# Moving ScalarE's gate copies, source normalisations and gate Silu within the scan stage of a selective-scan block

## The diff under test

On ScalarE, the copy of gate tile 0 goes behind the next decay in unit 12, and that of gate tile 2 from the start of unit 13 to its middle, ahead of softplus. The four source normalisations of a token tile each, all in unit 12 before, are spread over units 12 and 13, and the two copies of source rows come later, in units 13 and 14. Silu of the gates with its two table loads moves from unit 14 to unit 0 of the next chunk, except in the last chunk. On TensorE gate product 2 goes from unit 12 to unit 13, gate product 3 ahead of the first source rows, and the second source rows into unit 14. VectorE's and GpSimd's programs are as before.

```diff
--- before.py
+++ after.py
@@ -1058,10 +1058,8 @@
                     keep_state(u - 1)
                 if s == 12 and back:
                     sources(c - 1, 0, 1)
-                if s == 13:
-                    gate_input(c, 2, SIDE)
-                if s == 14 and back:
-                    source_rows(c - 1, 1, SIDE)
+                if s == 13 and back:
+                    sources(c - 1, 2, 3)
 
                 decay(n + 1)
                 if s == 0 and front:
@@ -1090,15 +1088,15 @@
                     step_value(c + 1, 3, SIDE)
                     decayed(c + 1, 2)
                     decayed(c + 1, 3)
-                if s == 12:
-                    gate_input(c, 0, SIDE)
-                if s == 12 and back:
-                    sources(c - 1, 1, 2)
                 if s == 13 and back:
-                    source_rows(c - 1, 0, SIDE)
+                    sources(c - 1, 3, 4)
+                if s == 13:
+                    gate_input(c, 2, SIDE)
                 if s == 13 and front:
                     softplus(c + 1)
-                if s == 14:
+                if s == 14 and back:
+                    source_rows(c - 1, 1, SIDE)
+                if s == 14 and not front:
                     gates(c)
                 if s == 15 and back:
                     keys_first(c - 1)
@@ -1106,7 +1104,9 @@
                 if ahead:
                     decay(n + 2)
                 if s == 12 and back:
-                    sources(c - 1, 2, 3)
+                    sources(c - 1, 1, 2)
+                if s == 12:
+                    gate_input(c, 0, SIDE)
                 if s == 14 and back:
                     keys(c - 1, 0, SIDE)
                 if s == 15 and back:
@@ -1116,6 +1116,8 @@
                     decay(n + 3)
                 if s == 0 and front:
                     feature_rows(c + 1, 1, ROW)
+                if s == 0 and back:
+                    gates(c - 1)
                 if s == 1 and front:
                     conv_input(c + 1, 1, ROW)
                 if s == 2 and front:
@@ -1132,10 +1134,10 @@
                     step_value(c + 1, 2, ROW)
                 if s == 12:
                     gate_input(c, 1, ROW)
-                if s == 12 and back:
-                    sources(c - 1, 3, 4)
                 if s == 13:
                     gate_input(c, 3, ROW)
+                if s == 13 and back:
+                    source_rows(c - 1, 0, SIDE)
                 if s == 14 and back:
                     keys(c - 1, 1, ROW)
                 if s == 15 and back:
@@ -1429,14 +1431,13 @@
                 if s == 12:
                     gate_input(c, 0, SIDE)
                     gate_input(c, 1, ROW)
+                if s == 13:
                     gate_input(c, 2, SIDE)
+                    gate_input(c, 3, ROW)
                 if s == 13 and back:
                     source_rows(c - 1, 0, SIDE)
-                if s == 13:
-                    gate_input(c, 3, ROW)
-                if s == 13 and back:
+                if s == 14 and back:
                     source_rows(c - 1, 1, SIDE)
-                if s == 14 and back:
                     keys(c - 1, 0, SIDE)
                     keys(c - 1, 1, ROW)
                 if s == 15 and back:
```

## What the kernel has to compute

```python
xz = einsum('bld,ed->ble', xn, in_proj_w)
x_ssm, z = split(xz, 2)                      # z: the gates
x_ssm = silu(conv(x_ssm) + conv_b)
dt, B, C = split(einsum('bld,ed->ble', x_ssm, x_proj_w))
delta = softplus(dt @ dt_proj_w.T + dt_proj_b)
h_t = exp(delta_t * A) * h_{t-1} + (delta_t * x_t) * B_t     # 512 channels x 16 states, 4096 tokens
y_t = sum_s h_t * C_t + x_t * Dp
out = einsum('ble,de->bld', y * silu(z), out_proj_w) + residual
x1 = x + layernorm(out)
src = layernorm(x1)                          # "sources": keys and values are made of them
```

## Baseline

| what | value |
|---|---|
| fastest of the timed executions | 1638.33 us |
| profiled execution, slowest core | 1638.6 us |
| its span | 1636.6 us (the 8 cores: 1631.0 to 1636.6) |
| VectorE (DVE) busy | 1351.6 us, 83% |
| TensorE (PE) busy | 1295.4 us, 79% |
| ScalarE (ACT) busy | 992.0 us, 61% |
| GpSimd (POOL) busy | 865.0 us, 53% |

### Profiler output for the unedited kernel

One profiled execution on the slowest core, in us unless ns is written; L12 is line 12 of the kernel. 1 busy time (PEld: TensorE's weight loads), 2 busy tenths in 40 slices (PEclk: granted clock), 3 DMA queues, 4 the chain that ended last, 5 costly groups with the idle time before them and its releaser, 6 DMA issues. The chain is left out here.

```text
span 1636.6 us, 23174 instructions; the slowest of 8 cores (1631.0 to 1636.6 us)
## 1 busy us (share of the span) xinstructions
PE 1295.4 (79%) x8514; PEld 516.0 (32%) x8514; DVE 1351.6 (83%) x1723; ACT 992.0 (61%) x1713; POOL 865.0 (53%) x443
## 2 busy tenths in 40 slices
PE   8666777767767767767767547789999999996996
PEld 5221222322322322322322212413333333323664
DVE  4998998998998998998998999488889889851213
ACT  5567568668668668667667547307677777773220
POOL 2777788888888887888887888320000000000000
PEclk9786787997997996896996757959999999997998
DMA  4133233333243332342342233497210111100000
GB/s 110 55 66 60 57 79 86 67 102 86 62 107 82 63 110 76 68 110 71 73 97 72 79 97 101 113 243 210 65 39 20 39 39 20 20 1 1 0 0 13
DMA packets 58224, 117.09 MB, mean 72 GB/s; under 512 B 6760, under 2 KB 30704, under 8 KB 56576
## 3 DMA queue, kind: packets, MB, share of 16 engines
q1 hardware_dynamic: 57104, 113.33, 28.3%
q0 software_dynamic: 432, 1.57, 0.3%
q10 hardware_dynamic: 576, 0.72, 0.2%
HBM read 94.89 MB, written 20.71 MB: 71 GB/s over the span
## 5 line engine op out<-in xcount | busy, mean ns | idle before, releaser
L708 DVE TENSOR_TENSOR_SCAN mamba_hs<-m_bank,mamba_carry,mamba_dBx 128x512 f32<-128x512 f32 x512 | 621.4, 1261 | 27.5 <-issue 22.0
L563 POOL TENSOR_TENSOR mamba_hc<-mamba_hs,mamba_c_rows 128x2048 f32<-128x2048 f32 x128 | 589.2, 4604 | 67.7 <-DVE mamba_hs L708 41.7
L1010 ACT ACTIVATE m_bank<-mamba_delta,mamba_small 128x512 f32<-128x512 f32 x512 | 352.7, 689 | 290.7 <-DVE mamba_hs L708 286.2
L1671 ACT ACTIVATE attention_probs<-attention_bank 128x512 f32<-128x512 f32 x512 | 267.6, 602 | 135.0 <-PE attention_bank L1760 134.9
L670 DVE TENSOR_TENSOR mamba_dBx<-m_bank,mamba_dx 128x1536 f32<-128x1536 f32 (+1 forms) x127 | 245.0, 1929 | 19.5 <-PE m_bank L1268 19.5
L1290 PE MATMUL m_bank<-mamba_hc,mamba_ident 32*32 32x512 f32 x4096 | 177.3, 724 | 80.8 <-POOL mamba_hc L563 79.7
L1769 PE MATMUL attention_bank<-attention_kst,attention_qst 96*128 96x512 bf16 x512 | 205.1, 404 | 15.7 <-DMA attention_qst<-q_scratch 13.8
L1631 POOL COPY attention_vh<-attention_vtok 128x512 f32<-128x512 f32 x16 | 9.7, 612 | 354.6 <-PE attention_bank L1783 343.1
L1760 PE MATMUL attention_bank<-attention_qst,attention_kst 99*128 99x512 bf16 x512 | 193.5, 386 | 3.4 <-ACT attention_probs L1671 3.0
L1700 DVE TENSOR_REDUCE attention_mx<-attention_bank 128x1 f32<-128x512 f32 x256 | 160.2, 683 | 20.6 <-PE attention_bank L1769 20.6
L1700 DVE TENSOR_REDUCE attention_mx_early<-attention_bank 128x1 f32<-128x512 f32 x256 | 163.2, 684 | 14.8 <-PE attention_bank L1769 11.2
(11 more groups left out here) (226 smaller groups left out, 1574.8 us busy)
## 6 DMA issues: line engine op xcount, KB each, us to landing
mamba_c_rows<-rows_scratch SPq DMA_DIRECT2D x64, 512.0 KB, 5.1
mamba_b_rows<-rows_scratch SPq DMA_DIRECT2D x80, 256.0 KB, 6.7
k_scratch<-mamba_k_parts SPq DMA_DIRECT2D x48, 128.0 KB, 6.4
attention_kst<-k_scratch SPq DMA_DIRECT2D x16, 384.0 KB, 4.6
src_scratch<-mamba_srcc SPq DMA_DIRECT2D x8, 512.0 KB, 2.6
attention_kst<-k_scratch SPq DMA_DIRECT2D x16, 256.0 KB, 5.4
attention_vtok<-v_scratch SPq DMA_DIRECT2D x1, 4096.0 KB, 23.8
own_w<-in_W SPq DMA_DIRECT2D x2, 2048.0 KB
```

Source lines behind the costliest of these rows:

```text
L563: nc.gpsimd.tensor_tensor(hc[:, u % 2, 0:tiles, :], hs[:, u % 2, 0:tiles, :], c_rows[:, n % C_SLOTS, u % C_GROUP:u % C_GROUP + 1, :].broad ...
L708: nc.vector.tensor_tensor_scan(hs[:, u % 2, ct, :], bank[:, DA_BANKS[n % 2], :], dBx[:, u % 2, ct, :], carry[:, u % NS, ct:ct + 1], ALU.mu ...
L1010: nc.scalar.activation(bank[:, DA_BANKS[n % 2], :], delta[:, c % 2, ct, :], ACT.Exp, scale=a_neg[:, ct, s:s + 1]).then_inc(dA_ready, 1)
L1671: nc.scalar.activation(probs[:, n // 2 % NP, n % 2, :], bank[:, SCORES + n % RING, :], ACT.Exp, scale=float(HD) ** -0.5).then_inc(exp_done, 1)
```

## Expected

VectorE was taken as the limit of the scan stage, busy 824.3 of 869 us. The sum 1638.6 + 24 (waits for Silu) - 12 (late units) gave 1650.6, say 1650 us, 8 times in 10 between 1639 and 1662.

## Timing with the edit

Run time went up by 1.6%.

The changed kernel took 1667.07 us (median of 4 executions, 1665.84 to 1669.39). Its ratio to the kernel before is 1.0159, with a 95% interval of 1.0123 to 1.0196: some 26 us slower, outside the range that was forecast (1639 to 1662). The ratio leaves out executions in which one die ran at a lower clock, which the median of 1686.52 us for the kernel before contains; undisturbed, that kernel took 1638.33 and 1644.08 us. In the profiled execution the span went from 1636.6 to 1663.8 us, and the granted TensorE clock (the mean over a core's whole span) lay between 0.849 and 0.854 on the eight cores, where it was 0.856 to 0.867.

The account below looks back on a forecast made before the run.

Parts of the forecast that it names:

- That wait: Unit 0 to 1 of the next chunk: VectorE's gate product waits 3.5 us for Silu at seven boundaries, 24 us.
- the load back: Chunk boundary: the table load after Silu is hidden behind VectorE's wait and the gate product of 2.26 us.
- the whole cost of the move at VectorE's wait for Silu: Chunk boundary: moving Silu costs only VectorE's wait ahead of the gate product, 24 us; no later wait was counted.
- The gain of the late units (12 to 15), 12 us: Reordered gate copies and products: net gain estimated at 1.6 us a chunk, 12 us in all.
- two explicit steps for the gate copies: Units 12 and 13: first scan, 2.70 us late before, comes on time; second decay behind the copy, about 1 us idle.
- a gain on the later row: Late units: a saving on the later row, about equal to the hold on the step sizes; no separate size.
- a delay of the step sizes: Unit 13: third gate copy ahead of softplus holds the step sizes by about what the later row saves.

## Review

### Why the prediction was wrong

The main cause of the loss is the move of Silu with its two table loads behind the chunk boundary. With Silu put back into unit 14 and all else of the change kept, the kernel took 0.9998 of the time before; with Silu alone moved it took 1.0202. VectorE multiplies by the gates in unit 1 (a chunk of 512 tokens is worked in 16 units), in a fixed place of its list. It now stands idle there until Silu ends, 3.56 us at six boundaries and 2.86 us at the last, 24.2 us in all.

**That wait: right in mechanism and size.** The prediction put it at 3.5 us a boundary and 24 us in all, from the end of the feature-row copy plus a table load and Silu. It measured 24.2 us. It also said that the load back would be hidden, and it is. Letting VectorE do one scan and one product ahead of the gate product cut the wait to 4.4 us and brought the time from 1.0159 to 1.0063, and on seven of the eight cores the scan stage was then as short as before: the time was lost because VectorE had nothing else to do.

**What comes behind the wait: a missing term, 5.6 us.** The prediction ended its account when VectorE went on. But VectorE's next dBx product but one, that of unit 3, needs a B row which TensorE broadcasts, and this row now came late at six of the seven boundaries: 5.6 us of waits, where it was 0, and 6.4 us with Silu alone moved. The step that failed is the one that put the whole cost of the move at VectorE's wait for Silu: TensorE was held by it too. It waited 21.3 us for the gate products (2.5 us before), and the matmuls behind these waits ran at a lower granted clock. In the changed kernel the four matmuls ahead of the row began 3.0 us behind the product's end at all 48 boundaries (six on eight cores) and took 3.42 to 3.75 us. In the kernel before they began no earlier, 3.0 to 3.5 us behind that end, but took 1.95 to 1.99 us, and VectorE never waited. So the row waits go with TensorE's slow matmuls, and not with the point at which it began them.

**The gain of the late units (12 to 15), 12 us: mis-sized, it was at most half.** The prediction's two explicit steps for the gate copies held. The first scan of unit 13 lost its wait for the decay behind the copy (17.9 to 0.5 us) and the second got one of about 1 us, as forecast (5.8 us in all): 11.6 us gained, and 1.7 us more ahead of unit 15. The step that failed is the one that set two other effects off against each other, a gain on the later row and a delay of the step sizes. The waits for the B row in unit 13 did not shrink (6.6 and 7.3 us). And VectorE's sum of step sizes, which the prediction held to be late by a little, instead took longer: 15.9 us for seven, where it was 9.3, because it now begins 1.2 us ahead of the end of GpSimd's sum. (With softplus put ahead of the copy of gate tile 2, so that GpSimd's sum ends sooner, the seven took 10.2 us, and the time came to 1.0126.) That leaves 17.4 - 5.8 - 0.7 - 6.6 + 1.7 = 6.0 us. With Silu left in unit 14, most of this goes too: the scan of unit 15 then waits 7.8 us instead of 3.7, these places leave 1.0 us, and the ratio of 0.9998 shows no gain. So the parts do not add up: Silu's move alone costs some 33 us, the other moves alone nothing in the time, both together 26.

**The sum.** Forecast: 24 - 12 = +12 us, 1650 us. By the rows of the slowest core: 24.2 at the product, 5.6 behind it, 0.8 for the same row in the first chunk, 1.8 for rows in unit 6, less 6.0 in the late units and 2.9 in units 7 and 8, is 23.5 us, where first to last scan grew by 25.0 us and the time by some 26 us. The 1.8 us are there with Silu put back as well, so they belong to the other moves; where the last 1.5 us of the scan stage lie is not known. The direction was right, and the size was short by the row waits and by the half of the gain that did not come. The chance of 0.94 for a time within 2% fitted, but the range was too narrow on its upper side, since it held only the terms that I had priced.

### What to carry to other kernels

When work is moved on one engine, look up each reader of its result, and put the new end against the time at which that reader's engine comes to it: an engine with a fixed order stands still there, however idle the mover was before. Then follow who waits for that reader in turn, since a late product releases a second engine late as well, and that engine may come back slower: here TensorE's matmuls took nearly twice as long behind the wait. A gain found in one wait has to be carried through to the next meeting point: here each 2.7 us saved ahead of a scan shrank to 1.6 us one scan later and then ran into an operation that could only end after GpSimd's. And look at every core: the slowest one sets the time, but it need not show what a change does on the others.

### What the runs showed of the hardware

**A VectorE sum over two SBUF tiles waits for GpSimd without being shown as waiting.** L652 reads two SBUF tiles of 128x1024 and took 1.20 us where GpSimd's sum L479 had ended, 1.63 us when it began 0.55 us before the end of GpSimd's sum, and 2.28 us when it began 1.20 us before it; the difference stands in its busy time and in no wait. GpSimd's next product L563 took 5.49 us beside it, against 4.53 us where VectorE worked on no two SBUF tiles. The kernel before, where the sum began at GpSimd's end, 273.69 us:

```profile
271.33 2.36 POOL L479 TENSOR_TENSOR mamba_delta<-mamba_delta,mamba_soft 128x1024 f32<-128x1024 f32 x1 [3.69 <-ACT mamba_soft L945]
...
273.68 1.20 DVE L652 TENSOR_TENSOR mamba_delta<-mamba_delta,mamba_soft 128x1024 f32<-128x1024 f32 x1
```

The scans, which read one operand from PSUM, kept a mean of 1.26 us. The Trainium skill, "SBUF — State Buffer", section "SBUF: two separate sides", says that the port pair that both engines share is an exclusive lock held for a whole instruction, in a case like this one, and that the other fully blocks; these rows agree.

**The granted clock fell behind TensorE's wait.** Windows of 2 us at the boundary shown above, in the changed kernel (the window, its length, the busy time of PE, PEld, DVE, ACT and POOL, then the granted clock, the DMA share and GB/s):

```profile
813.00:815.00 2.00, 1.32 (x4) 0.25 (x2) 0.00 (x0) 1.99 (x2) 2.00 (x1) 1.00 0.88 327
815.00:817.00 2.00, 0.00 (x0) 0.00 (x0) 1.61 (x1) 1.97 (x3) 1.53 (x2) 1.00 0.13 45
817.00:819.00 2.00, 1.26 (x32) 0.29 (x32) 2.00 (x3) 0.53 (x3) 0.00 (x0) 0.59 0.00 0
819.00:821.00 2.00, 1.09 (x17) 0.36 (x2) 2.00 (x2) 2.00 (x3) 0.00 (x0) 0.50 0.00 0
...
823.00:825.00 2.00, 2.00 (x34) 0.23 (x32) 2.00 (x2) 1.21 (x3) 1.98 (x1) 0.70 0.00 0
```

After the idle stretch from 814.3 to 817.7 us the clock is at its lower level, 1.2 GHz (0.50), until some point in the window from 823 us. In it four matmuls of L1206 take 3.70 us, against 1.88 us for the four ahead of the wait. In the kernel before, the same four matmuls at the same distance behind the product's end ran at the higher level (a row of its timeline and the windows around it):

```profile
798.51 1.96 PE L1204 MATMUL m_bank<-mamba_xmT,mamba_w_in 128*128 128x512 f32 x4
...
795.00:797.00 2.00, 2.00 (x4) 0.64 (x2) 2.00 (x3) 0.25 (x1) 1.83 (x1) 0.50 0.97 158
...
799.00:801.00 2.00, 2.00 (x36) 0.61 (x34) 2.00 (x3) 0.95 (x3) 0.14 (x1) 1.00 0.00 0
```

There the clock was low ahead of that point (0.50) and up again by then. The difference of 3.70 and 1.96 us, 1.74 us, is more than the 0.56 us that VectorE waited for the row here. At the longest wait, 1.68 us, the four took 3.75 us and the two groups behind them 2.01 and 0.58 us instead of 1.14 and 0.39, together 2.85 us more. So by an estimate from these rows the row would have been in time at the higher level, and the lower clock accounts for the 5.6 us. That the wait of 3.42 us is what brought the clock down is seen in the order of events alone: no run varied that wait by itself, and at the first of the boundaries the clock was down ahead of the wait already.

**A table load cost its own duration and no more.** Load, Silu and load follow each other at 812.10, 813.39 and 815.32 us, each 1.28 us for a load, and the next decay starts at 816.62. The Trainium skill, "ScalarE: Activation LUTs", section "What ACT_TABLE_LOAD costs", gives 1283 ns for the load, which agrees, and about 1380 ns more for a drain at each switch of sets, which is not seen here: the rows leave no gap, so here the measurement decides.
